# Turning the second normalization's result by transposing transfers inside SBUF instead of on TensorE

## What was changed

TensorE's four transposes of each sample and ACT's copy out of PSUM go. SP issues four transposing transfers per sample in their place, from `xqb` straight into `xqT`, in the same queue as its plain transfers. The waits between the turned keys and the turned inputs go with the bank they shared; `widen` waits for the transfers that read its buffer two samples earlier, and `up` for all transfers of its quad. The bf16 identity is gone as well, and the counts of the start-up semaphore follow.

```diff
--- before.py
+++ after.py
...
+            def inputs_turned(s):
+                q, k = s // R, s % R
+                sp.wait_ge(xqb_done, s + 1)
+                if q >= 2:
+                    sp.wait_ge(upf_done, MC * (q - 1))
+                for c in range(KC):
+                    sp.dma_start(xqT[q % 2][:, c, k * S:(k + 1) * S], xqb[s % 2][:, c * P:(c + 1) * P],
+                                 transpose=True).then_inc(xqT_in[s % 2], 16)
...
-            sp.wait_ge(c_dve, 3)
+            sp.wait_ge(c_dve, 5)
...
                 if filled(j - 1):
                     maxima(j - 1)
+                if first_quad(j - 5):
+                    inputs_turned(j - 5)
...
             for n in PERIODS:
-                a = (n + 2) * R
-                if quad(n + 2):
-                    for m in range(MC):
+                a, b = (n + 2) * R, (n + 1) * R
+                for m in range(MC):
+                    if quad(n + 2):
...
+                    if quad(n + 1) and m in (6, 9, 12, 15):
+                        inputs_turned(b + m // 3 - 2)
+                if quad(n + 2):
                     keys_spread(a + 3)
                     maxima(a + 1)
...
             def widen(s):
                 act.wait_ge(xq8_done, s + 1)
                 if s >= 2:
-                    act.wait_ge(xt_done, s - 1)
+                    act.wait_ge(xqT_in[s % 2], 16 * KC * (s // 2))
...
-            def turned(s):
...
-                nc.scalar.activation(xqT[q % 2][:, :, k * S:(k + 1) * S],
-                                     xq_bank_of(s)[:, 0:D].rearrange("p (c t) -> p c t", c=KC), ACT.Copy).then_inc(xqT_done, 1)
...
             def keys_turned(s):
...
-                if filled(s) and s >= 6:
-                    pe.wait_ge(xqT_done, s - 5)
                 if s % R == 0 and s >= FILL:
                     pe.wait_ge(attn_done, s)
-                    pe.wait_ge(xqT_done, s - R)
-                if s % R >= 2 and s >= FILL:
-                    pe.wait_ge(xqT_done, s - R - 1)
...
             def values(s):
...
-                    pe.wait_ge(xqT_done, s)
+                    pe.wait_ge(kT_done, s + R)
...
-            def inputs_turned(s):
-                pe.wait_ge(xqb_done, s + 1)
...
-                for c in range(KC):
-                    mm = nc.tensor.transpose(xq_bank_of(s)[:, c * S:(c + 1) * S], xqb[s % 2][:, c * P:(c + 1) * P], ident_b[:])
-                mm.then_inc(xt_done, 1)
...
             def up(q, m):
                 t = q * MC + m
                 if m == 0:
-                    pe.wait_ge(xqT_done, R * (q + 1))
+                    for i in range(2):
+                        pe.wait_ge(xqT_in[i], 16 * KC * 2 * (q + 1))
...
-            dve.wait_ge(c_pool, 3)
-            nc.vector.tensor_copy(ident_b[:], ident_f[:]).then_inc(c_dve, 2)
```

More of the change, by code:

```diff
@@ L54, in build @@
         ident_f = sb("ident_f", [P, P], F32)
-        ident_b = sb("ident_b", [P, P], BF16)
         ones_f = sb("ones_f", [P, HD], F32)
@@ L109, in k_bank_of @@
             return bank[1] if s < 2 * R else k_bank
-        def xq_bank_of(s):
-            return (bank[1] if s < R else k_bank)[:].bitcast(BF16)
         def maxT_bank(s):
@@ L143, in build @@
         st2_done, mv2_done, ve2_done, rstd2_done = map(sem, ("st2_done", "mv2_done", "ve2_done", "rstd2_done"))
-        xq8_done, xqb_done, xt_done, xqT_done = map(sem, ("xq8_done", "xqb_done", "xt_done", "xqT_done"))
+        xq8_done, xqb_done = map(sem, ("xq8_done", "xqb_done"))
+        xqT_in = [sem(f"xqT_in{i}") for i in range(2)]
         upg_done, upf_done, gelu_done, act_done = map(sem, ("upg_done", "upf_done", "gelu_done", "act_done"))
@@ L460, in _ @@
                     keys_hi(j + 1)
-                if first_quad(j - 6):
-                    turned(j - 6)
                 if filled(j - 2):
@@ L499, in _ @@
                         widen(b + m // 3 - 1)
-                    if quad(n + 1) and m in (7, 10, 13):
-                        turned(b + m // 3 - 2)
                 if quad(n + 2) and n >= 0:
                     nc.scalar.preload_act_table_set(EXPS)
-                if quad(n + 1):
-                    turned(b + 3)
                 for i in range(R):
@@ L716, in _ @@
             pe.wait_ge(c_pool, 3)
-            pe.wait_ge(c_dve, 3)
+            pe.wait_ge(c_dve, 5)
             for j in range(STEPS):
@@ L751, in _ @@
                     maxima_turned(j - 1)
-                if first_quad(j - 5):
-                    inputs_turned(j - 5)
             for n in PERIODS:
@@ L773, in _ @@
                             scores_for_max(a + 1, m - 12)
-                    if quad(n + 1) and m in (6, 9, 12, 15):
-                        inputs_turned(b + m // 3 - 2)
                 for i in range(R):
@@ L916, in _ @@
             for i in range(R):
-                nc.vector.memset(kT[i][KR:KR + 1, :].bitcast(F32), 1.0)
+                nc.vector.memset(kT[i][KR:KR + 1, :].bitcast(F32), 1.0).then_inc(c_dve, 1)
             normed(0)
-            dve.wait_ge(c_pool, 3)
-            nc.vector.tensor_copy(ident_b[:], ident_f[:]).then_inc(c_dve, 2)
             keys_lo(0)
```

## What the kernel has to compute

```python
# x: 64 x 128 x 512 f32, ctx: 64 x 128 x 128 f32
def layer(x, ctx, Wc, bc, w_gating, w_linear):
    x = x + xattn(layernorm(x), ctx, ctx) @ Wc.T + bc     # 4 groups x 4 heads of 32
    h = layernorm(x).astype(E4M3)
    g = gelu(h @ w_gating[0].astype(E4M3))                # 512 -> 2048, out bf16
    f = h @ w_gating[1].astype(E4M3)
    return x + (g * f).astype(E4M3) @ w_linear.astype(E4M3)
```

## Where the time went without the edit

| what | before |
|---|---|
| median of 3 runs | 1268.13 us (1268.05 to 1270.4) |
| profiled execution, its own time | 1269.3 us |
| its span in the trace | 1267.7 us |
| mean granted clock of TensorE | 0.991 |
| PE busy | 1214.0 us, 96% |
| DVE busy | 813.0 us, 64% |
| ACT busy | 627.1 us, 49% |
| POOL busy | 285.8 us, 23% |
| DMA queue q1, share of 16 engines | 37.0% |
| chain that ended last | PE 92%, DMA 3%, DVE 2% |

### One profiled run, no edit

How to read it: one execution, slowest core, us unless ns; L and a number is a source line. 1 busy time by engine, 2 the same in 40 slices (tenths; PEclk the granted TensorE clock), 3 DMA queues, 4 the chain that set the end, 5 groups by cost and what they waited for, 6 DMA issues and landing times.

```text
span 1267.7 us, 19119 instructions
## 1 busy us (share of the span) xinstructions
PE 1214.0 (96%) x6224; PEld 627.9 (50%) x6224; DVE 813.0 (64%) x1422; ACT 627.1 (49%) x1122; POOL 285.8 (23%) x405
## 2 busy tenths in 40 slices
PE   3777999999999999999999999999999999999998
PEld 1442545545455554645545464554546455454543
DVE  4564767666666666666767666676666666765532
ACT  1454455464555556464554545545454554545332
POOL 3232222222122322122232222223212122221100
PEclk9897999999999999999999999999999999999999
DMA  8775824425252342525335252533525244251000
GB/s 224 176 151 92 165 85 129 130 88 166 72 156 88 123 137 79 170 67 154 99 112 148 75 163 72 150 109 101 154 75 157 84 142 117 93 150 43 1 34 34
DMA packets 91329, 144.66 MB, mean 114 GB/s; under 512 B 12768, under 2 KB 24032, under 8 KB 91232
## 3 DMA queue, kind: packets, MB, share of 16 engines
q1 hardware_dynamic: 87968, 140.30, 37.0%
q0 software_dynamic: 3264, 3.15, 3.0%
HBM read 85.20 MB, written 50.33 MB: 107 GB/s over the span
## 4 chain that ended last, share of the span: by engine, by line
PE 92%; DMA 3%; DVE 2%; issue 1%; SPq 1%; ACT 1%; ACTq 0%; DVEq 0%
PE bank L711 18%; PE bank L687 18%; PE bank L695 17%; PE bank L653 14%; PE bank L616 5%; PE bank L593 5%; PE bank L630 5%; PE bank L634 4%; PE bank L544 2%; DMA kbd<-kT 2%; PE bank L559 2%; PE bank L669 1%; PE bank L603 1%; SPq L212 1%; DVE negmax L855 1%
## 5 line engine op out<-in xcount | busy, mean ns | idle before, releaser
L447 ACT ACTIVATE gate<-bank 128x512 bf16<-128x512 f32 x256 | 152.4, 595 | 292.4 <-PE bank L687 291.0
L855 DVE TENSOR_REDUCE negmax<-bank 128x4 f32<-128x512 f32 x256 | 174.2, 690 | 189.4 <-PE bank L593 189.3
L687 PE MATMUL bank<-xqT,wg 128*128 128x512 bf16 x1024 | 264.1, 380 | 0.0
L695 PE MATMUL bank<-xqT,wg 128*128 128x512 bf16 x1024 | 262.8, 379 | 0.1
L711 PE MATMUL bank<-wl,act_raw 128*128 128x512 fp8e4 x1024 | 250.3, 381 | 0.0
L905 DVE TENSOR_TENSOR act_raw<-bank,gate 128x512 fp8e4<-128x512 f32 x256 | 174.5, 683 | 47.0 <-PE bank L695 41.2
L413 ACT ACTIVATE probs<-bank 128x512 f32<-128x512 f32 x256 | 138.8, 591 | 122.0 <-PE bank L616 122.0
L317 POOL TENSOR_TENSOR attn_lo<-attn,attn_hi 128x512 fp32r<-128x512 f32 x64 | 83.6, 1306 | 353.3 <-ACT attn_hi L427 353.3
L593 PE MATMUL bank<-kbd,xT_hi 128*128 128x512 f32 x256 | 139.8, 546 | 21.6 <-DMA kbd<-kT 13.8
L695 PEld LDWEIGHTS bank<-xqT,wg 128*128 128x128 fp8e4 x1024 | 100.1, 98 | 121.1 <-ACT probs L413 0.6
L711 PEld LDWEIGHTS bank<-wl,act_raw 128*128 128x128 fp8e4 x1024 | 88.0, 98 | 117.2 <-issue 31.8
(11 more groups left out here) (60 smaller groups left out, 1429.5 us busy)
## 6 DMA issues: line engine op xcount, KB each, us to landing
qT<-hi_scratch SPq DMA_DIRECT2D x128, 256.0 KB, 3.7
x_t<-in_x SPq DMA_DIRECT2D x64, 256.0 KB, 2.8
hi_scratch<-xT_hi SPq DMA_DIRECT2D x64, 256.0 KB, 2.0
lo_scratch<-xT_lo SPq DMA_DIRECT2D x64, 256.0 KB, 2.1
qT<-lo_scratch SPq DMA_DIRECT2D x64, 256.0 KB, 3.2
kbd<-kT SPq DMA_DIRECT2D x256, 64.0 KB, 2.4
out<-out_t SPq DMA_DIRECT2D x64, 256.0 KB, 2.1
ctx_t<-in_ctx SPq DMA_DIRECT2D x16, 256.0 KB, 3.0
```

The source lines that it names most:

```text
L447: nc.scalar.activation(gate[t % 2][:], g_bank[t % 2][:], ACT.Gelu_apprx_tanh).then_inc(gelu_done, 1)
L687: mm = nc.tensor.matmul(g_bank[m % 2][:], wg8[:, 0, c, m * P:(m + 1) * P], xqT[q % 2][:, c, :], start=(c == 0), stop=(c == KC - 1))
L695: mm = nc.tensor.matmul(f_bank[m % 2][:], wg8[:, 1, c, m * P:(m + 1) * P], xqT[q % 2][:, c, :], start=(c == 0), stop=(c == KC - 1))
L855: nc.vector.tensor_reduce(negmax[s % 2][:].rearrange("p (j g) -> p g j", j=J)[:, g, :], b[:].rearrange("p (j t) -> p j t", j=J), AX.X, ALU ...
```

## A guess before measuring

It took TensorE as the bound in the periods, with 92% of the chain that ended last. 1268.1 - 12.8 (turning matmuls) - 2.9 (waits) + 5 (fill and late landings) = 1257 us, range 1250 to 1304 us.

## On the chip

Change in run time: +9.2%.

| what | before | changed |
|---|---|---|
| median | 1269.27 us (1268.05 to 1274.02, 4 runs) | 1386.9 us (1381.87 to 1389.77, 4 runs) |
| ratio, 95% interval | | 1.0923 (1.0891 to 1.0956) |
| span in the trace | 1267.7 us | 1387.9 us |
| mean granted clock of TensorE | 0.991 | 0.946 |
| PE busy | 1214.0 us, 96% | 1231.7 us, 89% |

The kernel is 9.2% slower. TensorE is busier in microseconds although 256 matmuls are gone, which is already a sign that it ran at a lower clock for part of the time.

The account below looks back on a forecast made before the run.

Parts of the forecast that it names:

- four turning matmuls per sample: TensorE's fixed order: taking these matmuls out saves 0.20 us per sample, 12.8 us for sixty-four samples.
- 2.9 us of waits: TensorE's list of waits: the turned keys' waits for ACT's copy of the inputs, 2.9 us in all, go.
- a turning issue like one of the four key issues: SP queue: a transposing issue was estimated to cost what one kbd issue does, 2.42/4 = 0.6 us.
- just in time: SP queue, four issues put in behind 614.24: they end at 616.64, maxima land near 618.4, before the scores of 619.28.
- 5 us for all late landings and the start: Whole kernel: an allowance of 5 us added for fill and late landings.
- the right way to the other side: SP queue: issues of 1.2 us, maxima 1.5 us late, fourteen periods of 3.5 us, 1304 us; slower by over 0.2%: 0.39.
- 2 us from the next key transfers and maxima: SP queue, if an issue takes 1.2 us: the kbd issues and next maxima slip by another 2 us.

## Review

### Why the prediction was wrong

The main cause of the measured 1386.9 us is the time for which SP is held. Four turning issues of a sample take 5.0 us of an engine that issues in a fixed order, and those of two samples per quad stand just ahead of the small transfer of the negated maxima and of the last key transfers. TensorE then waits 6.3 us on average ahead of the scores of each of fourteen periods, and after such a wait, in the period read closely, it ran for 6.4 us at 0.53 of its clock. This was shown from both sides: plain, unturned copies cut into twice as many issues, which hold SP as long (4.9 to 5.9 us for a sample), gave 1391.1 us, and the same turning transfers with those of two samples issued behind the urgent ones gave 1301.75 us.

The prediction's steps in turn:

- It said that TensorE is the bound and that its four turning matmuls per sample cost 0.20 us, 12.8 us for 64 samples, with 2.9 us of waits on top. The mechanism was right and its size was too large. With the transfers left out and the feed-forward fed constants the kernel took 1260.91 us, which is 8.9 us less than before. A period gained 0.69 us, close to the 0.8 us of four turnings. The start gained nothing: the load of contexts that ends the first period came 2.1 us later than before. There TensorE often waits for others, and the 2.9 us of waits stood there too, as two waits at 81 and 95 us.
- It priced a turning issue like one of the four key issues, at 0.6 us. This is the step that failed most. The trace has 1.23 us for one. With plain, unturned copies in the same places the kernel took 1280.75 us and with the turning ones 1386.9 us, so this term carries 106 us of the miss. A plain copy of the same block takes the 0.60 us that was assumed, so block and queue were judged rightly and the kind of transfer was not. The Trainium skill, "VectorE: DVE Perf Modes", section "The three transpose paths", gives 1309 ns for a 128x128 bf16 block by the DMA crossbar. The 1.23 us for which an issue holds SP agrees with it within 6%, while the landing 2.4 us after the issue does not.
- It counted only the issues directly ahead of the maxima, and found them "just in time" with 0.84 us to spare. The issues of the first two samples had already made the queue late: the key issues that used to start 8.1 us ahead of the scores (611.20 and 619.28 us) started 6.0 us ahead of the point where TensorE ran dry (673.08 and 679.1 us), so 2.1 us were gone before the third sample's issues began. For that reason 5 us for all late landings and the start was too little even at the price assumed: with plain copies in the same places the kernel took 1280.75 us, 19.8 us more than without transfers, 24 us above the prediction and 11 us slower than before. Even the price assumed would not have made the kernel faster.
- It named the right way to the other side, an issue of 1.2 us, but priced it at 1304 us. The wait it worked out, 1.5 us for the first maxima, was 5.5 us in the period read closely, for the backlog of 2.1 us just told, for four issues that took 5.4 us and not 4.8, and for a landing of 2.7 us in place of the median of 1.8 (in the period of the kernel before from which it worked, it was 2.1 us). It then expected 2 us from the next key transfers and maxima, which the trace has not: in their place came 1.8 us on average of lower clock behind each long wait. Nine periods came out 7.6 us longer each, where it had 3.5. The start cost 22.6 us more, for which this case had no term.

The start's 22.6 us divide in two. In the changed kernel the last load of contexts in the fill comes at 145.38 us, where it was 129.46 us, so 15.9 us arise in the fill and 6.7 us in the first period, which has the long wait as well. In the fill, too, the loss goes with the time that SP is held: the same load came at 132.26 us without transfers, at 136.77 us with plain copies, and at 144.16 us with plain copies in twice as many issues. These are single executions, and 3.6 us of the 15.9 are there before the first turning issue at 83.1 us: the first matmul that reads spread keys starts at 25.14 us, where it was 21.53 us. What stays open is where those 3.6 us come from, and which waits of the fill carry the rest, as no run changed the order of the fill alone.

### What to carry to other kernels

An engine that issues transfers in a fixed order is a resource with a busy time, though the profile's busy shares leave it out: add up the issues ahead of every urgent transfer, back to the last point where the queue stood empty, and do this with the duration of that very kind of issue. Work moved from the bound engine to such a queue should stand behind what that engine waits for next. A wait of some microseconds on TensorE is to be priced with the slower clock that can follow it, which here added 1.8 us to waits of 6.2 us.

### What the runs showed of the hardware

- A turning issue of a 128x128 bf16 block holds SP for 1.23 us and a plain one of the same block for 0.60 us. A plain one of half the block (64 partitions, 16 KB) takes as long as the whole, 0.60 us at the median, and eight of them 4.9 to 5.9 us. Between these two sizes the number of issues counts, not their bytes.
- From issue to landing a turning transfer took 2.4 us at the median, a plain one of the same block 1.9 us. The Trainium skill, "Advanced Engine Details and Errata", section "X-Bar Transpose (TRN2)", says that such DMAs are as fast as regular ones; in this case the measurement decides, and says 0.5 us more in landing and twice the time in issue.
- After 5.5 us of idleness TensorE was granted 0.53 of its clock for 6.4 us of work, at 684.6 to 691.0 us, and full speed again from there. With the turning of two samples issued behind the urgent transfers the waits were shorter, and their length alone did not tell what came: after 3.19 us it was granted 0.52 for the next 6.4 us, after 3.70 us full speed.
- The small transfer of the maxima, 8 KB, landed 1.8 us after its issue at the median in the kernel before, 2.7 us after it in the period of the changed kernel read closely, and 3.9 us after it as the last of eleven issues that went out within 6.8 us.
